# Expert gates by way of DRAM and a ring of SBUF buffers, in place of selection products

### What is the reference?

```
logits = tokens @ router_w.T ; probs = softmax(logits)
rw, re = top_k(probs, 2) ; rw = rw / max(rw.sum(-1), 1e-12)
combine = zeros(N, 8).at[arange(N), re].set(rw)
out = tokens
for e in range(8):
    h = gelu(tokens @ w1[e] + b1[e]) ; y = h @ w2[e] + b2[e]
    out = out + combine[:, e:e+1] * y
```

### What was edited?

- **Gates.** Routing no longer makes bf16 parts. `gates` holds, in f32, the 8 gates, two copies rounded to fp32r and the rest after rounding (for the biases), 32 values for each of 8 chunks. PE turns them with 4 + 4 f32 transposes (`turn_gates`, at the end of slots 59 and 60) into bank 3, ACT copies each turn to `gate_rows` in SBUF (`read_gates`, ahead of the key work of that slot in ACT's order), SP stores the two halves to DRAM (`store_gates`, slots 60 and 61), waits for the stores, and loads them again.
- **Ring.** `load_gates(b, q)` loads the gates of units 2q and 2q+1, two rows of 512 values, onto all 128 partitions of one of 5 buffers (`GATES`), 512 KB, six slots ahead of their use. It waits for `scaled_done` of the units that used the buffer before. There are 32 such loads a sample, and 8 small ones (24 rows of 512) for the biases.
- **Scale.** `scale` multiplies `hid` by the buffer in SBUF and waits for `gate_loaded` instead of `spread_pe`. `spreads` is gone from PE.
- **Banks.** `moe_bank` takes two banks in turn, so the first `down` of a chunk waits for `fin_done` of the chunk before the last one.
- **Biases.** One fp32r product (`b2x` by `bias_rows`) in place of the bf16 one.
- **SP's order** is written slot by slot; the stores, the loads of x and those of keys and queries stand where their waits end.

```
-                def spreads(n):
-                    ...
-                    for r in range(2):
-                        nc.tensor.matmul(spread_bank(n + r), spread_bf[on(r), (i + r) % E, :], chunk(parts_t, i // E)[on(r), :],
-                                         start=True, stop=True).then_inc(spread_pe, 1)
                 def down(n):
                     if e == 0:
-                        if n:
-                            pe.wait_ge(fin_done, n // E)
+                        if n >= 2 * E:
+                            pe.wait_ge(fin_done, n // E - 1)
-                        nc.tensor.matmul(moe_bank, b2s[:, :], chunk(parts_t, c), start=True, stop=False)
+                        pe.wait_ge(bias_loaded[n // E % 2], n // E // 2 * 16 + 16)
+                        nc.tensor.matmul(moe_bank(n // E), b2x[:, :], bias_rows[n // E % 2][:, :].bitcast(F32R), start=True, stop=False)
...
+                def turn_gates(b, h):
+                    ...
+                    for t in range(TPC):
+                        last = nc.tensor.transpose(turned[:, t * 128:(t + 1) * 128], gates[:, t, h * 4:h * 4 + 4, :].rearrange("p c k -> p (c k)"),
+                                                   ident[:, :])
+                    last.then_inc(gates_pe, 1)
...
                 def scale(n):
+                    k = n // 2 % GATES
                     dve.wait_ge(hid_done, n + 1)
-                    dve.wait_ge(spread_pe, n + 1)
+                    dve.wait_ge(gate_loaded[k], n // 2 // GATES * 16 + 16)
                     if n >= 3:
                         dve.wait_ge(moe_pe, n - 2)
-                    nc.vector.tensor_tensor(scaled[n % 3][:, :], hid[n % 3][:, :], spread_bank(n), ALU.mult).then_inc(scaled_done, 1)
+                    nc.vector.tensor_tensor(scaled[n % 3][:, :], hid[n % 3][:, :], gate[k][:, n % 2 * CH:(n % 2 + 1) * CH], ALU.mult).then_inc(scaled_done, 1)
...
+                def load_gates(b, q):
+                    c, n = q // 4, b * UNITS + 2 * q
+                    if q == 0:
+                        sp.wait_ge(gates_stored, b * 32 + 32)
+                    if n >= 2 * GATES:
+                        sp.wait_ge(scaled_done, n - 2 * GATES + 2)
+                    some = lambda first, count: d["gates"][b:b + 1, c * W + first:c * W + first + count, :]
+                    k = n // 2 % GATES
+                    sp.dma_start(gate[k][:, :], some(q % 4 * 2, 2).rearrange("a r n -> a (r n)").broadcast_to([128, 2 * CH])).then_inc(gate_loaded[k], 16)
...
```

More of the change, by code:

```diff
@@ L1628, in phase_attention @@
     UNITS = NCH * E
-    LAG, RING = 3, 12
+    LAG, RING, GATES = 3, 12, 5
     with ExitStack() as ctx:
@@ L1652, in phase_attention @@
         num_w, den_w = two("num_w", [128, W]), two("den_w", [128, 3 * HEADS])
-        den, rec, rows = sb("den", [128, CH]), two("rec", [128, CH]), sb("rows", [128, CH])
+        den, rec = sb("den", [128, CH]), two("rec", [128, CH])
+        rows = den
         fix = two("fix", [128, CH])
-        prob, comb, rest, exl = [sb(n, [128, NT, E]) for n in ("prob", "comb", "rest", "exl")]
+        prob, comb, rest = [sb(n, [128, NT, E]) for n in ("prob", "comb", "rest")]
+        exl = rest
         top, tot = sb("top", [128, NT]), sb("tot", [128, NT])
         more, same = [ATT[:, k * (HW // 2):(k + 1) * (HW // 2)].rearrange("p (t e) -> p t e", e=E * E) for k in range(2)]
-        parts, parts_t = sb("parts", [128, NT, 4, W], BF16), sb("parts_t", [128, HW], BF16)
+        gate_rows = ATT[:, 0:2 * CH]
+        gates = ATT[:, HW // 2:HW // 2 + NT * W].rearrange("p (t c k) -> p t c k", c=NCH, k=W)
+        gate = [sb(f"gate{k}", [128, 2 * CH]) for k in range(GATES)]
+        bias_rows = two("bias_rows", [128, CH])
         hid, scaled = [[chunk(hid_scaled, j * 3 + k) for k in range(3)] for j in range(2)]
@@ L1819, in turn_parts @@
-                def turn_parts(b, h):
-                    if h == 0:
-                        pe.wait_ge(parts_done, b + 1)
-                        pe.wait_ge(kt_done, min(b + 2, B) * KVS)
-                        pe.wait_ge(vt_done, min(b + 2, B) * KVS)
-                    else:
-                        pe.wait_ge(parts_act, b * 2 + 1)
-                        pe.wait_ge(parts_dve, b * 2 + 1)
-                    for t in range(NT // 2):
-                        last = nc.tensor.transpose(turned[:, t * 128:(t + 1) * 128], parts[:, place(h * NT // 2 + t), :, :].rearrange("p r e -> p (r e)"),
-                                                   ident_bf[:, :])
-                    last.then_inc(parts_pe, 1)
+                    nc.tensor.matmul(moe_bank(n // E), w2[:, e, :], scaled[n % 3][:, :], start=False, stop=(e == E - 1)).then_inc(moe_pe, 1)
@@ L1925, in unit @@
                         down(n - LAG)
-                    if n % 2:
-                        spreads(n - 1)
                 def attend(b, i):
@@ L1969, in _ @@
                             unit(b * UNITS + i)
-                        if b >= 0 and i == TURN_REST:
-                            turn_parts(b, 1)
                         if 0 <= b + 1 < B:
@@ L1990, in gelu, with read_gates @@
                     nc.scalar.activation(hid[n % 3][:, :], hid_bank(n), ACT.Gelu, bias=b1[:, n % E:n % E + 1]).then_inc(hid_done, 1)
-                def read_parts(b, h):
-                    act.wait_ge(parts_pe, b * 2 + h + 1)
-                    nc.scalar.activation(parts_t[:, h * 2048:h * 2048 + 1024], turned[:, 0:1024], ACT.Copy).then_inc(parts_act, 1)
+                def read_gates(b, h):
+                    act.wait_ge(gates_pe, b * 2 + h + 1)
+                    nc.scalar.activation(gate_rows[:, h * CH:(h + 1) * CH], turned, ACT.Copy).then_inc(gates_act, 1)
                 def relu(b, m):
@@ L2095, in _ @@
                 setup(nc.vector.memset(eps_a[:, :], EPS_ATT))
-                setup(nc.vector.memset(parts[:, :, :, :], 0.0))
-                setup(nc.vector.memset(b2s[:, :], 0.0))
+                for k in range(2):
+                    setup(nc.vector.memset(bias_rows[k][:, :], 0.0))
                 for k in range(2):
@@ L2183, in _ @@
                 grid = lambda t: t.rearrange("p t (e f) -> p t e f", f=E)
-                part = lambda j: parts[:, :, :, j * E:(j + 1) * E]
-                to_four = lambda t: t[:, :, :].unsqueeze(2).broadcast_to([128, NT, 4, E])
+                by_place = lambda t: t.rearrange("p (t r h) e -> p t r h e", t=TPC, h=2)
+                part = lambda j: gates[:, :, :, j * E:(j + 1) * E]
                 def route(b, j, link):
@@ L2263, in _ @@
                             scale(n)
-                        if b >= 0 and i == TURN_REST:
-                            read_parts(b, 1)
                         if 0 <= b + 1 < B:
@@ L2316, in shape_constants @@
     c = np.arange(128)
-    spread = np.zeros((4, 4, E, E, 128))
-    spread[:, :3] = np.eye(E)[:, :, None]
     rows = np.zeros((128, 2 * NCH - 1))
```

171 lines of the change are left out of this document (84 added, 87 removed).

### What did one profiled run look like?

The page is one execution under the profiler, slowest core; times in us unless marked ns, Lnnn a source line. Parts: engine busy times, 40 slices in busy tenths (PEclk is TensorE's granted clock), DMA queues, the critical chain, the costliest instruction groups (busy, mean ns, idle before and its releaser), DMA issues. The chain is left out here.

```text
span 3573.9 us, 67007 instructions
## 1 busy us (share of the span) xinstructions
PE 3138.9 (88%) x27077; PEld 1714.4 (48%) x27136; DVE 1680.7 (47%) x2348; ACT 1521.9 (43%) x2263; POOL 814.7 (23%) x694
## 2 busy tenths in 40 slices
PE   6676682999999966999987699999999999999999
PEld 1176221555555533666654445445464645445444
DVE  6633385676776420111112445445454545445453
ACT  4311451567667631222213445444454534444433
POOL 3500440344444321111100121121212121121221
PEclk7678675999999967999997899999999999999999
DMA  5601774033433236777765412213141322213000
GB/s 194 224 11 27 247 303 193 24 133 148 167 142 141 104 123 171 211 211 211 211 184 193 147 54 73 93 54 118 47 135 49 106 83 71 90 57 108 12 14 22
DMA packets 192537, 438.59 MB, mean 123 GB/s; under 512 B 33340, under 2 KB 100156, under 8 KB 183740
## 3 DMA queue, kind: packets, MB, share of 16 engines
q1 hardware_dynamic: 192356, 436.20, 36.8%
HBM read 247.40 MB, written 188.75 MB: 122 GB/s over the span
## 5 line engine op out<-in xcount | busy, mean ns | idle before, releaser
L2129 DVE TENSOR_TENSOR d_hid_scaled<-d_hid_scaled,d_ps 128x512 f32<-128x512 f32 x512 | 331.4, 684 | 604.9 <-PE d_ps L1816 553.4
L1805 PE MATMUL d_ps<-d_hid_scaled,d_w 128*128 128x512 f32 x1024 | 525.9, 595 | 8.0 <-DVE d_X L2135 3.7
L1990 ACT ACTIVATE d_hid_scaled<-d_ps,d_b 128x512 f32<-128x512 f32 x512 | 349.8, 686 | 384.1 <-PE d_ps L1794 370.9
L1533 PE MATMUL c_ps<-c_pad,c_weight 32*32 32x512 f32 x13824 | 474.6, 602 | 27.2 <-ACT c_pad L1485 18.3
L1533 PEld LDWEIGHTS c_ps<-c_pad,c_weight 32*32 32x32 f32 x13824 | 289.4, 103 | 212.3 <-issue 128.6
L1792 PE MATMUL d_ps<-d_tnh,d_w1h 128*128 128x512 f32 x512 | 296.9, 580 | 9.2 <-ACT d_hid_scaled L1990 9.2
L2077 POOL CAST d_tnh<-d_TN 128x512 fp32r<-128x512 f32 x64 | 40.0, 624 | 972.2 <-PE d_ps L1794 935.0
L1164 PE MATMUL b_ps<-b_hid,b_w2s 128*128 128x512 f32 x512 | 260.5, 593 | 0.0
L1594 DVE COPY c_pad<-c_P 128x1024 f32<-128x1024 f32 x48 | 33.4, 696 | 415.4 <-PE c_ps L1533 380.5
L1485 ACT ACTIVATE c_pad<-c_P 128x1024 f32<-128x1024 f32 x48 | 51.8, 1079 | 393.2 <-PE c_ps L1533 373.3
L1805 PEld LDWEIGHTS d_ps<-d_hid_scaled,d_w 128*128 128x128 f32 x1024 | 195.8, 191 | 44.6 <-DVE d_hid_scaled L2129 2.3
(11 more groups left out here) (270 smaller groups left out, 5781.4 us busy)
## 6 DMA issues: line engine op xcount, KB each, us to landing
scratch_qkv<-b_qkv SPq DMA_DIRECT2D x64, 768.0 KB, 3.5
c_P<-scratch_qkv SPq DMA_DIRECT2D x192, 256.0 KB, 4.7
scratch_agg<-c_out SPq DMA_DIRECT2D x192, 256.0 KB, 4.9
d_buf<-scratch_qkv SPq DMA_DIRECT2D x96, 512.0 KB, 4.3
d_buf<-scratch_agg SPq DMA_DIRECT2D x96, 512.0 KB, 3.8
p_X<-in_x SPq DMA_DIRECT2D x8, 2048.0 KB, 7.5
scratch_s<-p_X SPq DMA_DIRECT2D x8, 2048.0 KB, 6.3
m_X<-scratch_s SPq DMA_DIRECT2D x8, 2048.0 KB, 8.5
```

What stands on the lines that cost most here:

```text
L1533: end = nc.tensor.matmul(ps[on(i), k * QUADS + h, :].rearrange("p (b r w) -> p b r w", b=2, w=HB), weight[k][on(q), 2 * r + x, on(h)], pad ...
L1805: nc.tensor.matmul(moe_bank, w2[:, e, :], scaled[n % 3][:, :], start=False, stop=(e == E - 1)).then_inc(moe_pe, 1)
L1990: nc.scalar.activation(hid[n % 3][:, :], hid_bank(n), ACT.Gelu, bias=b1[:, n % E:n % E + 1]).then_inc(hid_done, 1)
L2129: nc.vector.tensor_tensor(scaled[n % 3][:, :], hid[n % 3][:, :], spread_bank(n), ALU.mult).then_inc(scaled_done, 1)
```

### How long did it take before?

| | |
|---|---|
| median of 3 runs | 3580.01 us (3578.22 to 3581.75) |
| span of the profiled execution, first to last instruction | 3573.9 us |
| outside the span, against the median | 6.1 us |
| the last stage, from the first `up` (2054.9 us) to the end | 1519 us |
| PE busy over the span | 3138.9 us (88%) |
| DVE, ACT, POOL busy | 1680.7, 1521.9, 814.7 us |

### What was predicted before the run?

PE, busy for 88% of the span, was taken as the bound. 109 + 11 + 7 - 8 - 10 - 1 = 108 us took the span from 3573.9 to 3466, with 6 us to the median 3472; range 3446 to 3522.

### Did it help?

Faster: a run takes 2.9% less time than it did.

The changed kernel takes 3471.74 us (median, 3469.45 to 3474.09), the one before 3579.79 beside it: a ratio of 0.9705, with a 95% interval of 0.9693 to 0.9717. Its profiled span is 3468.8 us against 3573.9. The last stage, from its first `up` on PE to the end of the program, went from 1518.9 to 1414.7 us; the stages ahead of it differ by 0.9. So of the 105.1 us between the two profiled executions 104.2 lie in the changed stage; the medians are 108.0 us apart. (Between executions of kernels whose earlier stages are the same, the stage's start moved by 14 us, from 2049.4 to 2063.7. The experiments are therefore compared by the length of the stage as well as by their times.)

What follows compares the result with a forecast made beforehand.

Steps and rivals of the forecast that it cites:

- A: Across all units, 256 pairs of selection products leave PE, at 0.32 to 0.50 us a pair; 109 us gained.
- B: At each change of round, two sets of 16 bf16 turns become 2 x 4 f32 turns; 11 us gained.
- C: At a chunk's first `down`, a second accumulator bank removes PE's wait for `finish`, 0.24 us each; 7 us gained.
- D: In slots 59 and 60, ACT copies turned gates before `kt` and `vt`, so PE waits; 8 us lost.
- E: Scales with two SBUF inputs are held up by POOL's splits and residuals; 10 us lost, bounds 0 and 56.
- F: At the stage's start, the first scale comes 4 us late, near 2063, while `up`s run; 1 us lost.
- G: The 256 new gate loads of 512 KB, issued six slots ahead, are hidden; cost 0.
- R1: Rival, cleaner: D and E cost nearly nothing, as ACT and DVE catch up within a slot; 3453 us, chance 0.24.
- R2: Rival: shared reads lie on the path, E at its bound of 56 us in place of 10; 3518, chance 0.22.
- R3: Rival, slower: the gate loads, all partitions reading the same 4 KB of DRAM, are the bound; 3678 us, chance 0.07.
- R4: Rival, nothing gained: gates come late at many places through SP's order; 3575 us, chance 0.04.

### Why was the prediction right, point by point?

The forecast was a span of 3466 and a time of 3472 us; 3468.8 and 3471.7 came. It holds up as a sum, but partly because errors of its terms cancel, and that the time is met to 0.3 us is luck. The span came out 2.8 us above the forecast. The 6 us added "between span and median" are no constant: every run for which both are on record is about 1.8 us longer than its span, so 4.3 of the 6.1 were a profiled execution of the kernel before that was shorter than the median. After the change span and median are 2.9 us apart. Where two kernels are compared by slots, these are sums over the stage.

| Term | Forecast | Measured | By |
|---|---|---|---|
| A products | +109 | +97 alone, about +102 in the changed kernel's trace | old kernel without them; slot 40 |
| B turns | +11 | about +16 | slots 63, 0, 1 less two turns |
| C bank | +7 | +3.6 to +5.3 | 15 places at 0.24 to 0.35 |
| D copy | -8 | -4.7 | slots 60, 61 |
| E shared reads | -10 | -6.6 | POOL on 8 columns |
| F start | -1 | about -6 | slots 0 to 5 of sample 0 |
| G loads | 0 | 0 to -5 | no loads; three buffers |
| sum | +108 | +99 to +106 | stage 104.2 |

**A** was right in its price (0.54 a plain pair, 0.47 with keys). The step that failed is "14 pairs followed by narrow products" at 0.32 each, read from one row for all of them. Five gave 0.32. Six gave nothing (13 us of the forecast), because the products behind them start together with the pair; the 12 us that slots 30 and 42 gave make up for most of this by luck.

The second failure is that waits of PE were taken as fixed: the earlier trace rows had 6.6 us a sample in which PE was not busy, and I had not asked where they were and whether they would grow. The wait in slot 40 went from 1.32 to 2.10 us, the one ahead of the second set of turns from 0.58 to 1.09, and the first was followed by the lower clock in four of seven samples. In the trace of the changed kernel this happens in one sample of seven after the same wait of 2.10 us, which gives back 4.7 of the 12 us that were missing. That these belong to the change is not shown: with one accumulator bank it is three of seven, without the loads none.

**B** was undersized: a round gains 3.15 us in slots 63, 0 and 1 and pays 0.84 for the gates' turns, 2.3 net and not 1.65. Half a microsecond of this is the wait that A had lengthened and that goes with the turns, so A's 97 and B's 16 should be read together: 113 where 120 were forecast. The turns themselves cost 0.42 (forecast 0.44).

**C** was a gain as forecast, 0.24 a place, but with 15 places and not 29. **D** was the right chain in the right slots, with 0.2 us of visible wait and 0.4 us a slot, not 0.6. The copies follow each other on ACT every 0.5 us (2612.36, 2612.86, 2613.33), not every 0.59. **E**'s own number was right in kind: scales of 1.66 and 1.76 us beside POOL were forecast as 1.2 to 2. The Trainium skill, "SBUF — State Buffer", section "Who interferes with whom", has a DVE instruction with two SBUF inputs and a GpSimd instruction that reads SBUF taking turns. The trace agrees: a mean of 799 ns beside POOL's full operations, 689 beside its short ones. On the path 36 of 89 us of added length were paid in one kernel, 6.6 of 57 in the other.

**F** failed in its step "the `up`s run meanwhile". They did not: the first gelu came at 2060.15, and not for want of gates, but because the relus were queued behind ACT's wait for them. The first scale followed at 2060.87, not near 2063. With the relus moved ahead 3 of the about 6 us come back. I had listed what is queued behind that wait for later rounds (in D) and not for the first. The bound given, -5, was passed by 1. **G** held: loads land after 4.6 us in the median (three buffers: 3.9), within the 7 us named, though the longest takes 9.0, with the DMA share near 0.5.

The rivals: R1 (D and E nothing) is 19 us away and D and E are visible at 11 us together. R2 had the right mechanism, and the operand alone in the old kernel met two thirds of its size (36 of 56 us). In the changed kernel B has removed the copy that stood behind the held-up scales, and 92 scales are held up in place of 124. R3 fell with the rows on the waits: a load of one 4 KB stretch of DRAM to all partitions lands in a median of 4.6 us, where the loads of keys and queries of 512 KB take 4.1, and even three buffers are filled ahead. (Its price had a slip: sample 7 would have decided from (127.7 - 6.4) / 32 = 3.8 us, not 3.6, which makes +99 about +95.) R4 fell: the queue waits 16.2 us in all for the stored gates, 8 times.

What stays open: when the clock falls. The scatter of single slots from kernel to kernel is mostly this. In samples 1 to 6 of the changed kernel slots 4 and 5 take 7.9 us at clock 1.00 or 9.4 to 9.5 at 0.82 after the same wait of 2.3 us, slots 40 and 41 take 4.4 at 1.00 or 5.9 at 0.71 after the same 2.10, and which samples get the lower clock differs from trace to trace. What decides it the runs do not tell. Each such place is worth 1.5 to 1.6 us, so differences of 3 to 5 us between the stages of two single traces are not safe unless the slots are looked at.

### What carries over to other kernels?

Price an operation by start to start at every kind of place where it stands, and count it as nothing where what follows starts together with it. The idle time that the bound engine already has is where gain will be lost: it comes to those waits sooner and they grow. Before adding a wait to an in-order engine, list what is queued behind it in the first round too; here four relus behind it were about half of the 6 us that the start cost, where 1 was forecast. And a contention's price is set by what stands directly behind the delayed instruction: measure it in the kernel that will have it, since it came to 36 us in one and 6.6 us in the other. And look at the granted clock of a slot before explaining why its length differs.
